# Paired raw weight buffers, column halves, and a second function pass on ScalarE in a four-layer mixture-of-experts kernel

**Trace summary.** The page is one execution under the profiler, slowest core; times in us unless marked ns, Lnnn a source line. Parts: engine busy times, 40 slices in busy tenths (PEclk is TensorE's granted clock), DMA queues, the critical chain, the costliest instruction groups (busy, mean ns, idle before and its releaser), DMA issues.

```text
span 2057.5 us, 33125 instructions
## 1 busy us (share of the span) xinstructions
PE 1603.7 (78%) x10588; PEld 1486.5 (72%) x10588; DVE 1444.0 (70%) x2914; ACT 878.0 (43%) x1701; POOL 505.0 (25%) x596
## 2 busy tenths in 40 slices
PE   3886399998488788885764988984797289999993
PEld 3776398988477777774564988884687189999993
DVE  4875777775787466666347777775875669898985
ACT  2441356664234222222213666651342157666761
POOL 2431134443142100000001333332432113323221
PEclk9996699999699689997756999997898589999997
DMA  2001376764300200000014766653001247666654
GB/s 72 1 0 42 121 232 206 236 207 140 101 0 1 77 21 0 0 0 0 1 41 144 228 213 206 210 186 106 11 0 42 97 167 242 212 222 211 249 193 141
DMA packets 152994, 235.66 MB, mean 115 GB/s; under 512 B 18280, under 2 KB 120828, under 8 KB 152892
## 3 DMA queue, kind: packets, MB, share of 16 engines
q1 hardware_dynamic: 141660, 203.74, 30.3%
q0 software_dynamic: 11232, 30.69, 4.5%
HBM read 210.66 MB, written 23.72 MB: 114 GB/s over the span
## 4 chain that ended last, share of the span: by engine, by line
PE 52%; DVE 22%; issue 13%; POOL 5%; DMA 4%; ACT 3%; SPq 1%; DVEq 0%; POOLq 0%; ACTq 0%
PE psum L1382 10%; PE psum L1384 10%; PE psum L1383 10%; PE psum L1822 3%; PE psum L1823 3%; PE psum L1824 3%; PE psum L901 3%; DVE w_parts L1611 3%; POOL probs L486 3%; DVE h_parts L1643 2%; DVE x L1750 2%; PE psum L562 2%; PE psum L2032 1%; DMA arena<-xn_scratch,ids_now 1%; PE psum L913 1%
## 5 line engine op out<-in xcount | busy, mean ns | idle before, releaser
L1382 PE MATMUL psum<-xT_parts,w_parts 128*128 128x256 f32 x1024 | 310.1, 303 | 70.7 <-DVE xT_parts L1625 50.7
L1383 PE MATMUL psum<-xT_parts,w_parts 128*128 128x256 f32 x1024 | 305.5, 298 | 0.0
L1384 PE MATMUL psum<-xT_parts,w_parts 128*128 128x256 f32 x1024 | 304.9, 298 | 0.0
L1382 PE MATMUL psum<-w_parts,h_parts 128*128 128x256 f32 x936 | 272.5, 291 | 3.3 <-DVE w_parts L1619 3.3
L1382 PEld LDWEIGHTS psum<-xT_parts,w_parts 128*128 128x128 f32 x1024 | 213.5, 209 | 77.2 <-issue 67.3
L1384 PE MATMUL psum<-w_parts,h_parts 128*128 128x256 f32 x936 | 265.3, 283 | 0.0
L1383 PE MATMUL psum<-w_parts,h_parts 128*128 128x256 f32 x936 | 265.2, 283 | 0.0
L1611 DVE TENSOR_TENSOR w_parts<-arena,w_parts 128x512 fp32r<-128x512 f32 x368 | 236.5, 683 | 32.8 <-ACT w_parts L1492 32.7
L1492 ACT CAST w_parts<-arena 128x512 fp32r<-128x512 f32 x368 | 210.4, 625 | 111.0 <-DMA arena<-in_L_ffn_gate_w 38.1
L1503 ACT CAST w_parts<-arena 128x512 fp32r<-128x512 f32 x276 | 163.0, 625 | 148.1 <-PE psum L1384 124.6
L1383 PEld LDWEIGHTS psum<-xT_parts,w_parts 128*128 128x128 f32 x1024 | 213.9, 209 | 0.0
(11 more groups left out here) (343 smaller groups left out, 3552.3 us busy)
## 6 DMA issues: line engine op xcount, KB each, us to landing
arena<-in_L_ffn_w SPq DMA_DIRECT2D x92, 512.0 KB, 4.9
arena<-in_L_ffn_W SPq DMA_DIRECT2D x92, 512.0 KB, 5.3
arena<-in_L_ffn_gate_w SPq DMA_DIRECT2D x46, 512.0 KB, 5.8
arena<-in_L_ffn_up_w SPq DMA_DIRECT2D x46, 512.0 KB, 5.3
arena<-in_L_ffn_down_w SPq DMA_DIRECT2D x46, 512.0 KB, 6.1
y_back<-ys_scratch SPq DMA_DIRECT2D x48, 256.0 KB, 3.7
xn_scratch<-arena SPq DMA_DIRECT2D x3, 2048.0 KB, 7.5
arena<-in_L_ffn_b SPq DMA_DIRECT2D x23, 128.0 KB, 4.3
```

The lines of the kernel that those rows point to most:

```text
L1382: t_eng.matmul(o, ah, bh, start=first, stop=False)
L1383: t_eng.matmul(o, ah, bl, start=False, stop=False)
L1384: return t_eng.matmul(o, al, bh, start=False, stop=last)
```

**Timings so far.**

- median of 3 runs: 2063.53 us (2057.67 to 2064.94)
- the profiled execution's own time: 2059.23 us
- span of the profiled execution: 2057.5 us
- mean granted TensorE clock: 0.867
- routed experts of layer 0, about: 230 to 510 us
- routed experts of layer 2, about: 1115 to 1410 us
- routed experts of layer 3, about: 1645 to 2035 us

**Reference program.**

```python
# layer 0
h = jax.nn.gelu(jnp.einsum('bnd,edf->benf', x, w1))
expert_out = jnp.einsum('benf,efd->bend', h, w2)
output = jnp.einsum('bne,bend->bnd', comb, expert_out)
...
# layer 2 (xb: the tokens gathered for each expert)
hmid = jax.nn.relu(jnp.einsum('ecd,edf->ecf', xb, W1) + b1[:, None, :])
yb = jnp.einsum('ecf,efd->ecd', hmid, W2) + b2[:, None, :]
...
# layer 3 (xe: the tokens gathered for each expert)
h = jax.nn.silu(jnp.einsum('ech,ehi->eci', xe, gate_w)) * jnp.einsum('ech,ehi->eci', xe, up_w)
ye = jnp.einsum('eci,eih->ech', h, down_w) * top_g[..., None]
```

**Change tried.** In layers 0 and 2 the raw buffers of the input weight and of the output weight become pairs, so that loads run up to two steps ahead, and input-weight loads go out before output-weight loads. Input weights are loaded and split by halves of their columns instead of their rows, and TensorE waits for each half as it comes to it, for output weights too. Of full blocks in layers 0 and 2, ScalarE applies the function a second time for every second group (p = 1 and 3) and so writes the rounded part itself. On ScalarE and VectorE the output weights' splits move behind the activations of the same quarter, VectorE's low part of the activations moves behind the input weights' splits, and the tokens' low part moves ahead of the last group's splits in all three layers. GpSimd stores the results of a step one step later, behind the next gather. SyncE waits for the stored tokens before the first loads.

```diff
+            loads_ahead = 2 if lead else 1
+            raw_in = [raw[0:2]] if lead else [[raw[m]] * 2 for m in range(n_in)]
+            raw_out = [raw[2], view(11264, 2048)] if lead else [raw[2]] * 2
...
             def h_half(u, z):
...
                     return (0, 1, 2, 3), (), (), ()
-                return ((0, 1), (2, 3), (), ()) if next_is_half else ((0,), (1,), (2,), (3,))
+                return ((0, 1), (2, 3), (), ()) if next_is_half else ((), (0,), (1,), (2, 3))
...
                 return ((0, 1), (2, 3), (), ()) if next_is_half else ((0,), (1,), (2, 3), ())
...
+            def quarter(q):
+                at = q % 2 * F + q // 2 * (F // 2)
+                return slice(at, at + F // 2)
...
                 wait_all(sp, routed)
+                sp.wait_ge(*tokens_stored(16))
...
-                        sp.wait_ge(*s_split[m](none_if_first(2 * s.t - 1 + h)))
-                        sp.dma_start(raw[m][:, h * F:(h + 1) * F],
-                                     w_ins[m][bass.ds(e, 1), h * P:(h + 1) * P, :].rearrange("a p f -> p (a f)"))\
-                            .then_inc(s_raw[m][h].sem, 16)
+                        sp.wait_ge(*s_split[m](none_if_first(2 * (s.t - loads_ahead) + 1 + h)))
+                        sp.dma_start(raw_in[m][s.u].rearrange("p (c f) -> p c f", c=DC)[:, :, h * (F // 2):(h + 1) * (F // 2)],
+                                     w_ins[m][bass.ds(e, 1), :, h * (F // 2):(h + 1) * (F // 2)]
+                                     .rearrange("a (c p) f -> p (a c) f", p=P))\
+                            .then_inc(s_raw[m][h][s.u].sem, 16)
...
-                    sp.wait_ge(*s_split2(none_if_first(2 * s.t - 1 + h)))
-                    sp.dma_start(raw[2][:, h * F:(h + 1) * F].rearrange("p (c o) -> p c o", c=FC // 2),
+                    sp.wait_ge(*s_split2(none_if_first(2 * (s.t - loads_ahead) + 1 + h)))
+                    sp.dma_start(raw_out[s.u][:, h * F:(h + 1) * F].rearrange("p (c o) -> p c o", c=FC // 2),
                                  w2[bass.ds(e, 1), h * F // 2:(h + 1) * F // 2, :].rearrange("a (c p) o -> p (a c) o", p=P))\
-                        .then_inc(s_raw2[h].sem, 16)
+                        .then_inc(s_raw2[h][s.u].sem, 16)
...
                     for h in range(2):
+                        if lead and of_in.exists():
+                            load_in(of_in, e_in, h)
                         if of_out.exists():
                             load_out(of_out, e_out, h)
-                        if of_in.exists():
+                        if not lead and of_in.exists():
                             load_in(of_in, e_in, h)
...
-                def step(s):
-                    if s.at(3).exists():
-                        gather(s.at(3))
+                def store(s):
                     g.wait_ge(*s_stored[s.u](16 * s.moved))
...
+                def step(s):
+                    if s.at(3).exists():
+                        gather(s.at(3))
+                    if not s.first():
+                        store(s.at(-1))
...
                 steps(g, step)
+                store(Step(0, NT - 1))
...
                 def hidden(s):
-                    for m in range(n_in):
-                        t_eng.wait_ge(*s_split[m](2 * s.t + 2))
                     t_eng.wait_ge(*s_xsplit(s.t + 1))
...
                         for m in range(n_in):
+                            if p % (s.n // 2) == 0:
+                                t_eng.wait_ge(*s_split[m](2 * s.t + 1 + p // (s.n // 2)))
                             o = bank(p if n_in == 1 else 2 * m + p % 2)
...
                 def output(s):
-                    t_eng.wait_ge(*s_split2(2 * s.t + 2))
                     t_eng.wait_ge(*s_y[s.u](s.it))
...
                                 t_eng.wait_ge(*s_hsplit(s.events + f // per_event + 1))
+                            if n == 0 and f % (FC // 2) == 0:
+                                t_eng.wait_ge(*s_split2(2 * s.t + 1 + f // (FC // 2)))
                             ins = product(o, ([z[:, f, n * P:(n + 1) * P] for z in left],
...
+            def high_by_scalar(s, p):
+                return not swiglu and not s.half and p % 2 == 1
...
+            def high_count(s, p):
+                if swiglu:
+                    return s.events + p + 1
+                return 2 * s.t + (p if s.half else p // 2) + 1
...
             def h_cols(s, z, p):
...
                     if q % 2 == 0:
-                        a.wait_ge(*s_raw[m][q // 2](16 * (s.t + 1)))
+                        a.wait_ge(*s_raw[m][q // 2][s.u](16 * (s.it + 1)))
                     if q == 0:
...
                             a.wait_ge(*s_hps(s.at(-1).events))
-                    a.copy(in_parts[m][s.u][0].rearrange("p c f -> p (c f)")[:, q * 512:(q + 1) * 512],
-                           raw[m][:, q * 512:(q + 1) * 512]).then_inc(s_hi[m].sem, 1)
+                    a.copy(in_parts[m][s.u][0].rearrange("p c f -> p (c f)")[:, quarter(q)], raw_in[m][s.u][:, quarter(q)])\
+                        .then_inc(s_hi[m].sem, 1)
...
                     if q % 2 == 0:
-                        a.wait_ge(*s_raw2[q // 2](16 * (s.t + 1)))
+                        a.wait_ge(*s_raw2[q // 2][s.u](16 * (s.it + 1)))
                     if q == 0:
...
                     a.copy(out_parts[s.u * lead][0].rearrange("p c o -> p (c o)")[:, q * 512:(q + 1) * 512],
-                           raw[2][:, q * 512:(q + 1) * 512]).then_inc(s_hi2.sem, 1)
+                           raw_out[s.u][:, q * 512:(q + 1) * 512]).then_inc(s_hi2.sem, 1)
...
                 def function(s, p, of):
-                    if kind == "gelu":
-                        a.activation(h_raw[:, p % 2, :], of, ACT.Gelu_apprx_tanh).then_inc(s_act.sem, 1)
-                        return
-                    if p == 0:
+                    into = [h_raw[:, p % 2, :]]
+                    if high_by_scalar(s, p):
+                        if p == 1:
+                            a.wait_ge(*s_mm2[s.u](s.it))
+                        into.append(h_cols(s, 0, p))
+                    if b1 is not None and p == 0:
                         a.wait_ge(*s_b1[s.u](16 * (s.it + 1)))
-                    per_chunk = P if s.half else SLOTS
-                    chunks = 512 // per_chunk
-                    for n in range(chunks):
-                        cols = slice(n * per_chunk, (n + 1) * per_chunk)
-                        ins = a.activation(h_raw[:, p % 2, cols], of[:, cols], ACT.Relu,
-                                           bias=b1_buf[:, s.u, chunks * p + n:chunks * p + n + 1])
+                    for to in into:
+                        if kind == "gelu":
+                            ins = a.activation(to, of, ACT.Gelu_apprx_tanh)
+                            continue
+                        per_chunk = P if s.half else SLOTS
+                        chunks = 512 // per_chunk
+                        for n in range(chunks):
+                            cols = slice(n * per_chunk, (n + 1) * per_chunk)
+                            ins = a.activation(to[:, cols], of[:, cols], ACT.Relu,
+                                               bias=b1_buf[:, s.u, chunks * p + n:chunks * p + n + 1])
                     ins.then_inc(s_act.sem, 1)
...
                             high_gated(s, q - 1)
-                        if not s.half and q == FPAIRS - 1:
-                            high_gated(s, q)
                     elif not s.half:
...
                             activate(Step(0, 0), p)
+                        if swiglu:
+                            high_gated(Step(0, 0), FPAIRS - 1)
                     high_x(Step(0, k))
...
                     for q in range(4):
-                        for q2 in quarters2(s.at(1).half)[q]:
-                            if s.at(lead).exists():
-                                high2(s.at(lead), q2)
+                        if not lead:
+                            for q2 in quarters2(s.at(1).half)[q]:
+                                high2(s, q2)
                         if s.at(1).exists():
...
                             high_x(s.at(2))
+                        if swiglu and q == FPAIRS - 1 and s.at(1).exists() and not s.at(1).half:
+                            high_gated(s.at(1), q)
+                        if lead and s.at(1).exists():
+                            for q2 in quarters2(s.at(1).half)[q]:
+                                high2(s.at(1), q2)
...
                     v.wait_ge(*s_hi[m](4 * s.t + q + 1))
-                    part = slice(q * 512, (q + 1) * 512)
-                    hi, lo = (z.rearrange("p c f -> p (c f)")[:, part] for z in in_parts[m][s.u])
-                    ins = v.tensor_tensor(lo, raw[m][:, part], hi.bitcast(FP32), ALU.subtract)
+                    hi, lo = (z.rearrange("p c f -> p (c f)")[:, quarter(q)] for z in in_parts[m][s.u])
+                    ins = v.tensor_tensor(lo, raw_in[m][s.u][:, quarter(q)], hi.bitcast(FP32), ALU.subtract)
                     if q % 2 == 1:
...
```

(31 more changed lines are left out.)

**Estimate beforehand.** TensorE, busy most of the time in three expert stages, was taken to wait mainly for the tokens' low part; 12, 9 and 8 us won there (29 us) plus 2 us for transfers gave 2032 us, range 2008 to 2056.

**After the run.** The edit saved 2.8% of the run time.

The changed kernel takes 2003.38 us (2000.69 to 2005.02) beside 2060.6 us of the kernel before in the same series: ratio 0.9722, 95% interval 0.9693 to 0.9751, faster by some 57 us. The profiled execution took 2001.91 us, with a span of 2000.2 us and a mean granted clock of 0.876.

What follows compares the result with a forecast made beforehand.

Steps and rivals of the forecast that it cites:

- The mechanism: Layers 0, 2, 3, short-block step: token split ahead of VectorE's last splits takes some 2.5 us off the chain's end.
- the sum: Three routed expert stages: 29 us of shorter token waits, plus 2 us for earlier transfers, giving 2032 us.
- the wait of layer 2: TensorE's wait for the tokens' low part in layer 2: 21.5 us, of which about 9 us would be won.
- 12, 9 and 8 us of shorter waits: TensorE's token waits: 12 of 16.8 us won in layer 0, 9 of 21.5 in layer 2, 8 of 11.3 in layer 3.
- 2 us for earlier loads: Paired buffers let transfers start earlier, but transfers hardly end TensorE's waits, so 2 us.
- The price on ScalarE: Repeated activations ahead of the token cast, 0.61 us each in layer 0, two 0.454 us halves in layer 2, hold back part.
- the strongest way to a slower kernel: Layers 0, 2: ScalarE ends last, column halves break up transfers; 15 waits growing 1 us each give 2079 us; slower 0.07.

**Why the prediction missed its range.**

**The mechanism was right.** The prediction said that TensorE waits, in the step behind a short block (a half block of 128 tokens), for VectorE's low part of the tokens (what rounding leaves over), and that putting it ahead of the last splits shortens that wait. That is the main cause of the measured gain of some 57 us. This move alone, made in the kernel before, gave 2016.33 us, ratio 0.9813 (0.9767 to 0.9858), about 42 us; with the tokens' low part made last in the changed kernel and nothing else altered, at a place a little later than before the change, the kernel took 2065.56 us, ratio 1.0012 (0.9993 to 1.0031), as slow as the kernel before.

**The step that failed is the sum: it priced the waits and nothing else, and the wait of layer 2 at half its size.** The prediction added 12, 9 and 8 us of shorter waits in layers 0, 2 and 3, and 2 us for earlier loads, and came to 2032 us with a lower bound of 2008 us; the time was 2003.38 us. In windows around the three stages TensorE's idle time fell by 38.0 us (76.8 to 38.8), of which 29 us were foreseen, but its busy time also fell by 21.0 us (872.2 to 851.2) with the number of matmuls unchanged. That busy time is the larger missing term: the granted clock behind a wait. In the kernel before, after five of the eight waits of 2.5 us in layer 0, the granted clock of the next 4 us was 0.57 to 0.65, and after the waits of 2.3 to 3.5 us in layer 2 it was 0.50 to 0.69; 0.50 is 1.2 of 2.4 GHz. In the changed kernel, after nearly all of the waits of 0.9 to 1.8 us that took their place, it was 1.00. Counting matmuls of 256 columns that started 0.18 to 0.26 us behind the one before instead of 0.12 us, layer 0 had 125 before and 71 after, and layer 2 had 193 and 94. The page of before showed a sign of it:

```profile
L1382 PE MATMUL psum<-xT_parts,w_parts 128*128 128x256 f32 x1024 | 310.1, 303 | 70.7 <-DVE xT_parts L1625 50.7
```

This matmul of the hidden product, which stands behind the wait, took 303 ns in the mean; the same line in the output product took 291 ns.

The smaller missing term is layer 2. Its idle time fell by 18.1 us where 9 us were foreseen, 4.7 us of it in three waits for gathers of tokens that the prediction did not count. Layers 0 and 3 came near their terms, with 11.1 us for 12 and 8.8 us for 8, but in layer 3 that is partly luck. The waits for the tokens, which the prediction took as 2.4 us each, were two of 3.2 us and six of 0.9 us or less there; they shrank from 11.3 to 6.6 us, and much of the rest came from one wait for ScalarE (3.7 to 1.1 us) and one for the output weights' split (3.3 to 2.2 us).

The Trainium skill, page "TensorE: Matmul & The Clock Gate", section "What's actually happening", says that the array's clock is gated by how busy the engine has lately been, at either 1.2 or 2.4 GHz. The trace agrees: 0.50 of full speed behind a wait of 3.5 us, 1.00 behind waits of 1.1 and 1.7 us.

That the clock is a cost of its own, beside the wait, is shown for layer 0: with the waits of the kernel before filled by spare products, the pauses between the real ones still 2.5 to 2.6 us, the granted clock behind all eight was 1.00 and the stage fell from 269.7 to 262.6 us. In layer 2 the filling overran the wait and waits for gathers grew, so that run shows nothing of the size there, and the whole kernel won nothing, 2061.35 us, ratio 0.9988 (0.9962 to 1.0014). In layer 3 the busy time fell by only 3.2 us, less than it differed between two executions of this stage with unchanged code (365.2 and 360.5 us), so no gain by the clock is shown there.

**The price on ScalarE was too high.** The prediction let ScalarE's second pass eat part of the gain and named it the strongest way to a slower kernel. Without the second pass the changed kernel takes 1997.74 us, ratio 0.9701 (0.9674 to 0.9728), within the interval of the whole change, 0.9722 (0.9693 to 0.9751). The pass neither carries the gain nor visibly costs any. In layer 2, where the prediction charged the most for it, the waits for tokens were 16.4 us without the pass and 16.0 us with it; in layer 0 they were 8.0 and 10.8 us, so there it held back some 3 us, where 4.8 us were charged.

**The paired buffers were undervalued, but not as a gain of their own.** The prediction gave them 2 us. With single buffers and the old order of loads, all else as changed, the kernel takes 2072.48 us, slower than before: ScalarE waits 44.2 us in layer 0 and 53.8 us in layer 2 for input weights. Yet the move of the tokens alone gains 42 us with single buffers. What needs the pairs is, by the waits, the late place of the output weights' splits: the queue of loads stood for up to 14.3 us at an output weight's load until VectorE's split had freed its buffer.

The Trainium skill, page "Perfetto Trace Analysis", section "Optimization Strategy", reads the same gap again and again on the engine that should be full as a possible lack of buffers for the next tile. Here the trace points elsewhere: with no buffer added, six of the eight gaps of 2.5 us in layer 0 fell to 1.0 us by the order of VectorE's work.

**What stays open** is the last 15 us, most of them in layer 2. Its stage went from 289.6 to 260.2 us, and the move of the tokens alone reached 271.9 us. Of the 11.7 us between, 7.4 us are busy time (253.07 and 245.68 us), with waits for tokens of up to 2.0 us in the one and mostly of 1.7 to 1.8 us in the other. With the old order of ScalarE and VectorE put back and all else as changed, the whole kernel took 2039.55 us, ratio 0.9907 (0.9879 to 0.9935), 19 us less than before, and the three waits for gathers in layer 2 (4.7 us) were gone; its profiled execution, 9.9 us faster than the median, had 270.0 us in layer 2. So the rest of the change wins something by itself. Whether the later stores, the pairs, the column halves, the second pass or the waits by halves give it was not tried one by one.

**What to carry to other kernels.**

Where a full engine waits at the same place in every round, look which instruction of the releasing engine comes last, and what stands ahead of it that nobody needs yet; moving one 0.7 us instruction by a few places was worth 42 us here, all else that changed some 15 us more. Price a wait of TensorE by the rows behind it too: if the granted clock there is below 1, the wait may cost its length and the slow matmuls after it (7 us for eight waits of 2.5 us in layer 0). And before an order makes a buffer come free later, see what is queued behind its reload.

**What the runs showed of the hardware.**

- In layers 0 and 2 of the changed kernel, six waits of 1.1 us and five of 1.7 to 1.8 us were followed by full clock, one of 1.8 us was followed by a granted clock of 0.65 over 4 us. Of waits between 2.9 and 3.1 us in layer 2 with the old order put back, one was followed by 0.61 and five by 1.00, and of eight waits of 2.5 us in layer 0 of the kernel before, five by 0.57 to 0.65 and three by 1.00; so waits of one length cost the clock in some cases and not in others.
- With input weights in column halves, the packets of the first queue rose from 141660 to 165212 for the same 203.74 MB; the median time to landing of layer 2's 92 weight loads, of which half are output weights loaded as before, went from 5.3 to 5.4 us, and no wait of TensorE for a load of weights shows in layers 0 and 2.
